# A graph network's node phases: two blocks turned at once, and weights padded with zeros to 128 by 128

### What is the reference?

```python
for l in range(3):
    x_i = x[dst]
    x_j = x[src]
    m_in = jnp.concatenate([x_i, x_j, edge_attr], axis=1)
    m = jax.nn.relu(m_in @ msg_w[l] + msg_b[l])
    agg = jax.ops.segment_sum(m, dst, num_segments=n)
    u_in = jnp.concatenate([x, agg], axis=1)
    x = jax.nn.relu(u_in @ upd_w[l] + upd_b[l])
```

### Which lines change?

The transposes take two blocks of 64 columns at once: one transpose of 128 x 128 leaves one block on partitions 0 to 63 of `ps` and the next on 64 to 127, two for a unit instead of four. ScalarE brings the halves back in order with two copies of 64 x 256 in place of one of 64 x 512. The update weights get 64 columns of zeros, so that a stationary operand of 128 columns replaces one of 64. `w_ij` gets 64 rows of zeros, and the matmuls of P and Q read all 128 partitions of `x_t_raw`, whose upper 64 GpSimd sets to zero once, before node 0.

```diff
@@ -133,12 +133,12 @@
         er_win = sb("er_win", [PART, 2, K, 6], BF16)
         er3 = sb("er3", [PART, NBP, 3], BF16)
         x_t_raw = sb("x_t_raw", [PART, GU * GB * PART])
-        w_ij_sb = sb("w_ij_sb", [D, 2 * D])
+        w_ij_sb = sb("w_ij_sb", [PART, 2 * D])
         w_e_sb = sb("w_e_sb", [WR, D])
         w_e_rest = sb("w_e_rest", [WR, D])
         w_e_part = sb("w_e_part", [WR, 3, D], BF16)
         w_e3 = sb("w_e3", [WR, 3, D], BF16)
-        w_u_sb = sb("w_u_sb", [PART, D])
+        w_u_sb = sb("w_u_sb", [PART, 2 * D])
         b_u_sb = sb("b_u_sb", [D, 1])
         mask = sb("mask", [WR, 4])
         p_rest = sb("p_rest", [PART, GB, D])
@@ -179,7 +179,8 @@
         bulk_a = shared[:, 0:NB * D].rearrange("p (b d) -> p b d", d=D)
         bulk_b = p3_raw[:, 0:NB * D].rearrange("p (b d) -> p b d", d=D)
         rows = rows_raw[:, 0:2 * K * D].rearrange("p (b t d) -> p b t d", b=2, t=K)
-        x_t = x_t_raw[0:D, :].rearrange("p (u n) -> p u n", u=GU)
+        x_t2 = x_t_raw[:, :].rearrange("p (u n) -> p u n", u=GU)
+        x_t = x_t2[0:D]
         agg0 = agg_raw[:, :].rearrange("p (b d) -> p b d", d=D + 1)
 
         agg1 = p3_raw[:, AT1:AT1 + NBP * (D + 1)].rearrange("p (b d) -> p b d", d=D + 1)
@@ -272,6 +273,7 @@
         s_we = sem("s_we")
         s_st = sem("s_st")
         s_zero = sem("s_zero")
+        s_under = sem("s_under")
         s_tr = sem("s_tr")
         s_ca = sem("s_ca")
         s_up = sem("s_up")
@@ -372,7 +374,7 @@
 
             def load_weights(n):
 
-                sp.dma_start(w_ij_sb[:, :], w_ij[ds(n * D, D), :]).then_inc(s_w_in, 16)
+                sp.dma_start(w_ij_sb[:, :], w_ij[ds(n * PART, PART), :]).then_inc(s_w_in, 16)
                 sp.dma_start(w_e_sb[:, :], w_e[ds(n * WR, WR), :]).then_inc(s_w_in, 16)
                 sp.dma_start(w_u_sb[:, :], w_u[ds(n * PART, PART), :]).then_inc(s_w_in, 16)
                 sp.dma_start(b_u_sb[:, :], b_u[ds(n * D, D), :]).then_inc(s_w_in, 16)
@@ -473,6 +475,10 @@
                 if last:
                     return
                 if isinstance(n, int) and n == 0:
+                    for b in range(2):
+                        pool.wait_ge(s_eout[b], 16 * ITERS)
+                    nc.gpsimd.memset(x_t_raw[D:PART, :], 0.0).then_inc(s_under, 1)
+                    pool.wait_ge(s_under, 1)
                     pool.wait_ge(s_x1d, 16)
 
                 def group(i, first):
@@ -598,15 +604,18 @@
 
                 def turned(i, first, g5, u):
                     act.wait_ge(s_tr, g5 + (u + 1))
-                    t = ps[0:D, u % 2, :]
                     if fresh:
                         if not first:
                             act.wait_ge(s_keep, g5 + (u + 1 - GU))
-                        nc.scalar.copy(x_t[:, u, :], t).then_inc(s_rl, 1)
+                        dest = x_t[:, u, :]
                     else:
                         hold_waits(act, s_past[3])
-                        nc.scalar.copy(xs_t[D:2 * D, ds((i * GU + u) * (GB * PART), GB * PART)], t
-                                       ).then_inc(s_ca, 1)
+                        dest = xs_t[D:2 * D, ds((i * GU + u) * (GB * PART), GB * PART)]
+                    dest = dest.rearrange("p (k j n) -> p k j n", j=2, n=PART)
+                    for j in range(2):
+                        last = nc.scalar.copy(dest[:, :, j, :], ps[j * D:(j + 1) * D, u % 2, 0:2 * PART].rearrange(
+                            "p (k n) -> p k n", n=PART))
+                    last.then_inc(s_rl if fresh else s_ca, 1)
 
                 def relu(first, g5, e):
                     u = e % GU
@@ -785,6 +794,8 @@
                 fresh = isinstance(n, int) and n == 0
                 end = isinstance(n, int) and n == LAYERS
                 pe.wait_ge(s_w_in, n * 64 + 64)
+                if fresh:
+                    pe.wait_ge(s_under, 1)
                 if not fresh:
                     pe.wait_ge(s_keep, n * PH)
 
@@ -796,9 +807,10 @@
                     if fresh and u >= 2:
                         pe.wait_ge(s_rl, g5 + (u - 1))
                     hold_waits(pe, s_past[1])
-                    for k in range(GB):
-                        last = nc.tensor.transpose(ps[0:D, u % 2, k * PART:(k + 1) * PART],
-                                                   stage[:, u, k, :], ident[:, :])
+                    for k in range(GB // 2):
+                        last = nc.tensor.transpose(ps[:, u % 2, k * PART:(k + 1) * PART],
+                                                   stage[:, u, 2 * k:2 * k + 2, :].rearrange("p b d -> p (b d)"),
+                                                   ident[:, :])
                     last.then_inc(s_tr, 1)
 
                 def update(i, first, g5, e):
@@ -810,7 +822,7 @@
                     if u >= 2:
                         pe.wait_ge(s_rl, g5 + (e - 1))
                     hold_waits(pe, s_past[1])
-                    nc.tensor.matmul(ps[0:D, 2 + u % 2, :], w_u_sb[:, :],
+                    nc.tensor.matmul(ps[:, 2 + u % 2, :], w_u_sb[:, :],
                                      xs_t[:, ds((i * GU + e) * (GB * PART), GB * PART)],
                                      start=True, stop=True).then_inc(s_up, 1)
 
@@ -825,7 +837,7 @@
                     hold_waits(pe, s_past[1])
                     for k in range(GB):
                         last = nc.tensor.matmul(ps[:, 4 + u % 4, k * 2 * D:(k + 1) * 2 * D],
-                                                x_t[:, u, k * PART:(k + 1) * PART], w_ij_sb[:, :],
+                                                x_t2[:, u, k * PART:(k + 1) * PART], w_ij_sb[:, :],
                                                 start=True, stop=True)
                     last.then_inc(s_pq, 1)
 
@@ -1382,6 +1394,11 @@
     masks[0:3 * DE, [0, 3]] = 1
     for part in range(3):
         masks[3 * DE + part, part] = 1
+    w_ij = np.zeros((LAYERS + 1, PART, 2 * D), mw.dtype)
+    w_ij[:LAYERS, 0:D, 0:D] = mw[:, 0:D]
+    w_ij[:LAYERS, 0:D, D:] = mw[:, D:2 * D]
+    w_u = np.zeros((LAYERS + 1, PART, 2 * D), uw.dtype)
+    w_u[1:, :, 0:D] = uw
     arrays = {
         "x": np.asarray(x),
         "src_cols": src_p.reshape(TILES, PART).T,
@@ -1392,10 +1409,9 @@
         "edge_t": np.concatenate([ef, np.zeros((pad, DE), ef.dtype)]).T,
         "attn_l": np.asarray(L0_gnn_attn_l)[None],
         "attn_r": np.asarray(L0_gnn_attn_r)[None],
-        "w_ij": np.concatenate([np.concatenate([mw[:, 0:D], mw[:, D:2 * D]], axis=2), none[:, 0:D].repeat(2, 2)]
-                               ).reshape((LAYERS + 1) * D, 2 * D),
+        "w_ij": w_ij.reshape((LAYERS + 1) * PART, 2 * D),
         "w_e": np.concatenate([w_e, none[:, 0:WR]]).reshape((LAYERS + 1) * WR, D),
-        "w_u": np.concatenate([none, uw]).reshape((LAYERS + 1) * PART, D),
+        "w_u": w_u.reshape((LAYERS + 1) * PART, 2 * D),
         "b_u": np.concatenate([np.zeros((1, D), ub.dtype), ub]).reshape((LAYERS + 1) * D, 1),
         "masks": masks,
     }
```

### Where does the old version spend its time?

How to read it: one execution, slowest core, us unless ns; L and a number is a source line. 1 busy time by engine, 2 the same in 40 slices (tenths; PEclk the granted TensorE clock), 3 DMA queues, 4 the chain that set the end, 5 groups by cost and what they waited for, 6 DMA issues and landing times.

```text
span 8922.7 us, 305646 instructions
## 1 busy us (share of the span) xinstructions
PE 5202.7 (58%) x103650; PEld 4789.9 (54%) x103650; DVE 6307.3 (71%) x24634; ACT 3112.3 (35%) x7461; POOL 6418.6 (72%) x6813
## 2 busy tenths in 40 slices
PE   3555555554566656665566666666666666666665
PEld 2444444443455556555555655555555566555664
DVE  7777777777766666666666666666666666666666
ACT  3444444444233333333343333333333333333333
POOL 5777777775477777777767777777766777777773
PEclk8666666666688888888888888888888878888888
DMA  4222222221111111111111111111111111111111
GB/s 70 43 43 44 43 43 43 43 44 35 47 36 36 36 36 37 36 36 36 33 40 37 36 36 36 36 36 36 36 34 40 36 36 36 36 36 36 37 36 46
DMA packets 423703, 349.07 MB, mean 39 GB/s; under 512 B 243373, under 2 KB 301645, under 8 KB 423375
## 3 DMA queue, kind: packets, MB, share of 16 engines
q0 software_dynamic: 212992, 220.23, 14.1%
q1 hardware_dynamic: 210639, 127.92, 5.3%
HBM read 307.66 MB, written 40.00 MB: 39 GB/s over the span
## 4 chain that ended last, share of the span: by engine, by line
POOL 64%; issue 25%; DVE 4%; PE 3%; DMA 2%; ACTq 1%; POOLq 1%; DVEq 0%; ACT 0%; SPq 0%
POOL rows_raw L455 64%; DMA rows_raw<-x_ext,idx 2%; PE ps L827 1%; DVE shared L1018 1%; PE ps L813 1%; DVE ps L1012 1%; ACTq L1356 1%; PE ps L800 1%; PE ps L730 0%; DMA idx<-in_src_cols 0%; DVE shared L996 0%; POOLq L321 0%; DVE p_raw L1007 0%; DVE agg_raw L1282 0%; DVEq L1356 0%
## 5 line engine op out<-in xcount | busy, mean ns | idle before, releaser
L455 POOL DMA_INDIRECT rows_raw<-q_table,idx x4992 | 4743.6, 950 | 1548.9 <-issue 1520.3
L912 PE MATMUL ps<-w_e,edge_f 128*128 128x64 bf16 x14976 | 1477.8, 215 | 2416.5 <-ACT hot_t L677 2409.8
L912 PEld LDWEIGHTS ps<-w_e,edge_f 128*128 128x128 bf16 x14976 | 946.0, 113 | 2504.3 <-ACT hot_t L677 2493.2
L455 POOL DMA_INDIRECT rows_raw<-x_ext,idx x1664 | 1587.1, 954 | 590.8 <-issue 586.5
L1282 DVE TENSOR_TENSOR agg_raw<-agg_raw,ps 128x128 f32 x4992 | 1398.8, 280 | 825.6 <-issue 533.5
L916 PE MATMUL ps<-shared,hot_t 128*128 128x64 bf16 x29952 | 1933.4, 215 | 0.0
L875 PE MATMUL ps<-shared 128*128 128x64 bf16 x29952 | 1598.0, 212 | 52.2 <-DVE agg_raw L1282 45.4
L916 PEld LDWEIGHTS ps<-shared,hot_t 128*128 128x128 bf16 x29952 | 1564.6, 113 | 0.0
L657 ACT ACTIVATE shared<-ps 128x512 bf16<-128x512 f32 x624 | 372.5, 597 | 3147.1 <-DVE ps L1318 3147.1
L1271 DVE TENSOR_SCALAR shared<-iota,relc 128x256 bf16<-128x256 bf16 x5016 | 1468.8, 293 | 0.0
L677 ACT COPY hot_t<-ps 128x512 bf16<-128x512 bf16 x2496 | 1384.2, 592 | 223.9 <-PE ps L891 220.4
(11 more groups left out here) (167 smaller groups left out, 4946.2 us busy)
## 6 DMA issues: line engine op xcount, KB each, us to landing
rows_raw<-q_table,idx POOLq DMA_INDIRECT x4992
edge_f<-e_parts SPq DMA_DIRECT2D x312, 192.0 KB
rows_raw<-x_ext,idx POOLq DMA_INDIRECT x1664
e_parts<-x_t_raw SPq DMA_DIRECT2D x104, 192.0 KB, 2.1
x_t_raw<-in_edge_t SPq DMA_DIRECT2D x104, 128.0 KB
q_table<-shared SPq DMA_DIRECT2D x75, 128.0 KB, 2.0
idx<-in_src_cols SPq DMA_DIRECT2D x416, 8.0 KB, 1.7
x_ext<-xs_t SPq DMA_DIRECT2D x2, 1617.0 KB, 22.3
```

What stands on the lines that cost most here:

```text
L455: nc.gpsimd.indirect_dma_start(dest[:, b, t, :], None, table, IndirectOffsetOnAxis(ap=idx[:, b, t:t + 1], axis=0)).then_inc(s, 16)
L912: nc.tensor.matmul(o, edge_f[:, b, h * H + t, :], w_e3[:, s, :], start=(s == 0), stop=False)
```

### How long did it take before?

| | us |
|---|---|
| median of 3 runs | 8920.92 (8919.36 to 8926.19) |
| the profiled execution, its own time | 8924.49 |
| span of its profile | 8922.7 |
| node phases in it, as read from the first and last work of TensorE in each: 0, 1, 2, 3 | 2284 to 2355, 4464 to 4530, 6647 to 6713, 8837 to 8909 |

### Did it help?

The kernel needs nearly the same time, 0.35% less.

| | before | changed |
|---|---|---|
| median of 6 runs, us | 8920.18 (8918.31 to 8926.19) | 8888.26 (8886.43 to 8891.13) |
| ratio | | 0.9965, 95% interval 0.9955 to 0.9975 |
| the profiled execution, its own time, us | 8924.49 | 8887.49 |
| span of its profile, us | 8922.7 | 8885.7 |

A forecast was written before the change was run, and what follows sets the result against it. The chain was taken to run through gathers in the edge phases, untouched, and TensorE in the node phases. Savings of 14 + 13 + 4 - 2 = 29 us gave 8892 us, range 8877 to 8908.

The forecast's parts named there:

- Its largest term: Middle two node phases: two transposes instead of four save 0.28 us a unit, 14 us in both phases.
- The middle phases, forecast at 14 us: Middle two node phases: 25 units each save 0.28 us through halved transposes, 7 us per phase; padded matmuls keep their times.
- TensorE's 2.36 us: Middle node phases: time per unit left to TensorE, with ScalarE at perhaps 2.1 us and VectorE also under it.
- The first phase, forecast at 13 us: First node phase: some 18 slow units give 9 us from halved transposes or 16 if the clock holds; counted 13.
- less 2 for the memset: Ahead of the first node phase: the memset beside VectorE's layernorm may cost 1 to 2 us; 2 is subtracted.
- That full rows might hold TensorE's clock: First node phase: full rows hold the clock up, units fall to about 2.1 us, giving 16 us; a little likelier than not.
- The last phase, forecast at 4 us: Last node phase: VectorE's norm owns half the chain; a 0.99 us transpose group is halved perhaps eight times, 4 us.
- The rival, a loss of clock in the middle phases: Middle node phases: TensorE, no longer gapless, loses its clock, adding 66 us, some 8962 us; slower by over 0.2%: 0.05.
- the slow units: Rival's middle node phases: 18 units in each phase take 4.5 us apiece at the lost clock, adding 66 us.

### Why the time came out near the forecast, and its reasons did not

The main cause of the 31.9 us is the zero padding. With the paddings alone the kernel gained 30.0 us over before (ratio 0.9963, 0.9949 to 0.9977), and with the paired transposes alone it gained nothing (ratio 1.0012, 0.9996 to 1.0028). The forecast of 29 us was right as a sum, and that is in part luck: the middle phases gave 5 us more than forecast, the first 1 less and the last 5 less. Its largest term stood on the wrong half of the change.

**The middle phases, forecast at 14 us: measured 19.0 (9.2 and 9.8), and from something else.** The forecast halved the transposes for 0.28 us a unit (half of 0.56; the rows give 0.55) and left the padded matmuls "at 1.07 and 1.16 us", since they stream as many columns as before. This is the step that failed. Halving the transposes was worth something only without the paddings: alone, it shortened the middle phase that ran at the full clock by 4.8 us (74.4 to 69.6), not 7. Durations of padded matmuls did barely move (1.07 to 1.02, 1.16 to 1.05 us), but the steps between them did: from start to start the update fell from 1.01 to 0.86 us and P and Q from 1.08 to 0.89, and with the paddings alone even the four unchanged transposes fell from 0.55 to 0.44. Where the update or P and Q is half-filled, the first weights of a step are not loaded early: before, the weight load of P and Q starts with its matmul after 0.81 us of idle; in the changed kernel 0.43 us ahead of it. The Trainium skill, "TensorE: Matmul & The Clock Gate", section "Step-by-step: what each phase is for", says that TensorE pulls weight loads ahead of matmuls in flight if row groups do not conflict or the load goes to the background weight buffer. The traces show that pull at the steps between full operands, and not next to a half-filled update or P and Q; a transpose of 64 columns did not hinder it. Which of the two conditions it is, no run here tells.

**What the paired transposes bring once the paddings are in: nothing in these phases.** Changed and paddings alone take 65.2 and 64.6 against 65.4 and 64.3 us. Pairing shortens TensorE's unit from 2.19 to 1.97 us, but units now come every 2.15 us on average. The chain that ended last shows why: in the kernel before it ran through TensorE alone in these phases, and with the paddings, paired transposes or not, it passes to VectorE some 14 to 26 us into the phase and from there on touches neither TensorE nor ScalarE. VectorE needs 1.88 us for a unit at best and 2.5 to 2.8 us for others, 2.29 us on average over five of them. The forecast saw VectorE under TensorE's 2.36 us and did not ask what happens when TensorE goes lower. That VectorE sets the pace is read from the chain, and was not tried by making it faster; ScalarE, busier still (35.33 of 40 us, 33.17 with one copy instead of two), is not on that chain.

**The first phase, forecast at 13 us, less 2 for the memset: measured 9.8.** That full rows might hold TensorE's clock was called a little likelier than not, and it is so: with 128 rows in P and Q the granted clock is 0.91, 0.83 and 0.99 over 40 us in three kernels and the phase takes 60.1 to 61.2 us; with 64 rows it is 0.50 (1.2 GHz) and the phase takes 70.1 to 70.7 us, whether the transposes are paired or not. Undoing the rows alone moves it from 60.9 to 70.2. Given the clock, 16 us was too much. The forecast's own figures, 18 units from 2.9 to 2.1 us, give 14. And while GpSimd's copies into `xs_t` run beside them, some of VectorE's operations take 0.7 to 1.3 us instead of 0.3 to 0.4 (one of each is at 2317.65 us, 1.25 us, within GpSimd's 3.23 us of copies), and a unit took 2.2 us in the middle of the phase (10 records each, 183 in 40 us), not 2.1. The memset itself ran 2.23 us beside the attention layer's last tiles, 78 us ahead of the first transpose, and cost nothing that can be seen.

**The last phase, forecast at 4 us: nothing, 84.8 to 85.5 us, and 85.0 with the paddings alone.** The step that failed is the silent assumption that the rest of the chain keeps its time when the transposes on it become shorter. Its chain in the changed kernel, around one norm of VectorE:

```profile
8823.78 0.66 PE ps L811 x2
8824.43 1.82 PE ps L825 x2
8826.26 0.62 PE ps L854 x4
8826.88 0.62 PE ps L811 x2
8827.50 1.85 PE ps L825 x2
8829.35 0.63 PE ps L854 x4
...
8830.67 1.50 DVE stat L1235
```

TensorE starts each group after an idle behind the norm and makes two units at the low clock. In the kernel before some groups do the same, while in one the second unit already ran at the high clock: its update and turning back took 1.15 and 0.40 us, where here they take 1.85 and 0.63. Summed over the chain of the whole phase, the transposes did fall, from 9.9 to 6.6 us, but the updates rose from 16.4 to 18.3, turning back from 4.9 to 5.7 and ScalarE from 1.6 to 2.3; VectorE's 39.5 us stayed. The granted clock over the phase's TensorE work (8804 to 8866, before 8841 to 8905) is 0.78 after and 0.89 before. So a saving of some 3 us by the transposes was there, and the lower clock took it back, with ScalarE's second copy beside it; why the clock comes back later was not tried.

**The rival, a loss of clock in the middle phases, forecast as the way to a slower kernel:** it did not come in the changed kernel, whose middle phases reached the full clock as before. Something like it came with the paired transposes alone: there one middle phase did not lose its clock but did not get it. TensorE was at 0.50 for the phase's first 40 us or so, in a window of 25 us among them busy for all 25.00; the phase took 87.3 us, and the kernel's runs spread from 8921 to 8978 us. The mechanism as put, gaps in TensorE's work, does not fit that window, which has none. Why the clock stayed low there and not in the other middle phase of the same run is open. The sum put for the rival was off too: against 66 us it set about 25 saved elsewhere, where the forecast's own terms outside the slow units come to some 19 us (13 + 4 - 2, and 4 for the other units), which gives 8968 us and not 8962. The Trainium skill, "TensorE: Matmul & The Clock Gate", section "What's actually happening", says that the clock gate is set by how busy TensorE has been; here it was busy without a gap and still at 1.2 GHz, so busy time as the profile counts it did not decide alone, and the trace has the last word.

Left over: 28.1 us are found in the four node phases, and 3.8 of the 31.9 us are not placed. The profiled pair differs by 37.0 us, of which 6.4 lie in the attention layer, whose length varied by 11 us among the six kernels profiled.

### What carries over to other kernels?

Where short matmuls of different kinds alternate, as here, read TensorE from start to start and look at the weight loads: one that starts with its matmul instead of ahead of it, behind a half-filled operand, is time that zeros in the weights may win back: here the padded matmuls took no longer (1.07 to 1.02 and 1.16 to 1.05 us). A matmul over 64 rows may also keep TensorE at its lower clock while the profile calls it always busy, so a granted clock of 0.50 in a busy stretch is a reason to try full rows. Before halving the work of the engine that bounds a stage, work out the next engine's time per unit, waits between its own operations included: here VectorE took back all that pairing would have given.

### What did the runs show of the hardware that was not expected?

- A half-filled fp32 matmul costs at the steps around it. At the full clock, with everything else equal, 64 columns instead of 128 in the update made the unit 2.31 us instead of 1.97, and 64 rows instead of 128 in P and Q did the same; both together 2.45. A transpose of 64 columns between full matmuls cost nothing at its steps.
- A weight load of 64 x 128 took 0.188 us and one of 128 x 128 0.192 (medians), so the zero rows load for nothing; one of 128 x 64, in the transposes, took 0.112. The Trainium skill, "TensorE: Matmul & The Clock Gate", section "LDWEIGHTS (loading the stationary operand)", says that the columns count and the rows do not; the trace agrees.
- In the first node phase TensorE ran at 1.2 GHz for 40 us in a row (2305 to 2345 us of the kernel before) while busy for 39.90 of them, and with the paddings alone at 0.99 of full speed while busy for 25.26 of 40; in that phase the two differ, for TensorE, by the 64 rows of zeros in P and Q.
